# A two-layer block (masked chunk attention, then top-2 of 8 experts): new order of head, tail and experts, relus and the choice in PSUM, GpSimd's additions and subtractions in pieces of 256 columns

## The chip, the cores and the metric

The kernel runs on all 8 NeuronCores of one Trainium2 chip. Each core takes one of the 8 batch elements (1024 rows of 128 numbers) and the whole of the adjacency matrix and the weights; nothing passes between cores. The metric is device microseconds (us) of the slowest core. A core has five instruction queues that run in order and wait on semaphores: TensorE (PE in the profile), VectorE (DVE), ScalarE (ACT), GpSimd (POOL) and SyncE (SP), the last of which only starts DMA transfers here.

## The reference, cut to what matters

```python
x = x + gnn(layernorm(x), adj)          # x: (8, 1024, 128)
x = x + ffn(layernorm(x))

def gnn(x, adj):                        # 4 heads of 32; 8 chunks of 128 keys
    q, k, v = x @ Wq.T + bq, x @ Wk.T + bk, x @ Wv.T + bv
    scores = einsum('bhnd,bhjcd->bhnjc', q, k_chunks) / sqrt(32)
    scores = where(mask == 0, -10, clip(scores, -10, 10))
    attn = softmax(scores, axis=-1)     # within each chunk of 128 keys
    ctx = einsum('bhnjc,bhjcd->bhnd', attn, v_chunks)     # chunks are summed
    out = ctx @ Wo.T + bo + x
    return layernorm(out) * gamma + beta

def ffn(x):                             # 8 experts of 256 hidden units
    logits = x @ Wg + bg + bias
    combine = softmax over the top 2 logits, 0 for the other experts
    h = relu(einsum('td,edh->teh', x, W1) + b1)
    y = einsum('teh,ehd->ted', h, W2) + b2
    return einsum('ted,te->td', y, combine)
```

All experts are computed for all rows, and the weights of the choice are multiplied in.

## The kernel before

The 1024 rows are split in two halves of 512 (`QC`), called half 0 and half 1. Every engine's program is written out by hand in the order in which it runs, and semaphores (`wait_ge`, `then_inc`) tie the engines together; there is no scheduler, so the order of the lines is the order of the work.

**Head.** The rows are normalised, transposed by TensorE and projected to q and k. To have full precision at the matmul's fast rate, q and k are split into an upper part (ScalarE, `upper_part`) and a lower one (VectorE, `lower_part`), and turned into zero-padded stacks, one per head. For columns 0 to 511 TensorE turns them (`turn_heads`) and ScalarE and VectorE copy them from PSUM (`copy_stack`). For columns 512 to 1023 the parts go out to memory and come back as the stacks by DMA (`stack_end` in SyncE's program): k's second half is needed from chunk 4 of the attention on, q's from chunk 8 on. VectorE also turns each piece of the adjacency matrix, 8 pieces of two chunks, into a bound for the clip (`make_bound`).

**Attention.** It runs over 16 chunks g (8 per half of the rows). For each, TensorE computes `scores`, two pairs of heads, VectorE clips and masks them (`clip`), ScalarE takes the exponential (`exp`), TensorE sums it (`sums`, tile `pden`) and multiplies by v (`context`, tile `pctx`), ScalarE turns the sum to its inverse by Ln and Exp (`ln_sums`, `one_over_sums`), VectorE multiplies (`normalise`, tile `part_ctx`) and GpSimd adds it up (`add_context`, tile `ctxs`). The steps of later lines trail by `LAG_...` chunks. Once half 0 is done, its output projection, two LayerNorms (`residual`, `stats2`, `centre`, `stats3`, `norm3`) and the transpose of its rows (`turn_x2`, `copy_x2`) are strewn among the last chunks.

**Choice.** `choose(c, i)` on VectorE computes for half c, in 12 short steps over 32 or 256 columns, how many experts have a larger logit, and from that the two weights; ScalarE gives one exponential in the middle (`exp_difference`). TensorE transposes the weights (`turn_comb`), and ScalarE copies them (`copy_comb`). The weights of experts 0 and 1 are spread over all partitions by a matmul (`spread_weight`), those of experts 2 to 7 by DMA through memory (`spread_weights`, tile `spread`).

**Experts.** n counts 16 pairs of half and expert. For each, TensorE computes the hidden units in two halves k of 128 (`up`, six matmuls of 512 columns into `scores`, two sets of banks), ScalarE applies bias and relu (`relu`, into SBUF tiles), VectorE multiplies by the weight of the choice (`weighted`), ScalarE rounds the product to its upper part (`upper_hidden`, `hid_hi`), and GpSimd or VectorE subtracts for the lower part (`lower_hidden`, `hid_lo`: both halves by GpSimd for n up to 6, from n = 7 the second one by VectorE). TensorE's `down` is six more matmuls and adds up in one bank. The LayerNorms and the choice of half 1 run between the experts of half 0. `lower_x2` gives the lower part of the transposed rows, for half 1 on GpSimd.

In the program of GpSimd, `weight_parts` splits W1 (4 pieces) and W2 (4 more) in the same way into upper and lower parts.

## Time and profile before

| | us |
|---|---|
| median of 3 runs | 155.8 (154.32 to 157.1) |
| the profiled execution, whole | 155.98 |
| its span on the slowest core, core 2, first to last instruction | 154.2 |
| spans of all cores | 149.2 to 154.2 |
| busy: TensorE | 131.3 (85%) |
| busy: VectorE | 125.5 (81%) |
| busy: ScalarE | 102.9 (67%) |
| busy: GpSimd | 85.8 (56%) |

The rows of the profile are those of core 2, the slowest. Busy time is an average over stages: head to about 19 us, attention to about 87, choice and experts from there to 151, and the last output transfer to the end. No engine is busy all the time, and the engine that the others wait for changes from stage to stage.

### The profile page before, as it was taken

How to read it: one execution, taken by the hardware profiler on the slowest of the kernel's cores; microseconds unless marked ns; L12 is line 12 of the kernel's file. 1: busy time of each engine (PE TensorE's matmuls, PEld its weight loads, DVE VectorE, ACT ScalarE, POOL GpSimd, SP SyncE). 2: the span in 40 equal slices, each digit the busy share in tenths (PEclk: the TensorE clock that was granted, in tenths of full speed). 3: DMA queues.
4: the chain of work that ended last, by engine and by line, in shares of the span. 5: the costliest groups of instructions: out<-in, count | busy, mean ns of one | idle time of the engine just before them, and what ended most of it. 6: DMA issues, size and time to landing. Idle time of an engine off the chain costs nothing.

```text
span 154.2 us, 2131 instructions; the slowest of 8 cores (149.2 to 154.2 us)
## 1 busy us (share of the span) xinstructions
PE 131.3 (85%) x670; PEld 74.6 (48%) x670; DVE 125.5 (81%) x218; ACT 102.9 (67%) x166; POOL 85.8 (56%) x79
## 2 busy tenths in 40 slices
PE   5976899929999997996599969898978889999951
PEld 5954664222342332532112646465765557878640
DVE  1388899729599999999995582999999977999960
ACT  3125589944598896886488545779747699687711
POOL 7200999401775398935734242668996576636730
PEclk9999999975899999999959999999999999999985
DMA  4999313895999100000000000870000008600001
GB/s 89 225 288 333 141 60 134 187 245 201 215 210 348 47 0 0 2 0 0 4 0 0 0 2 9 166 242 0 0 2 0 0 25 206 254 0 0 2 0 68
DMA packets 6555, 14.29 MB, mean 93 GB/s; under 512 B 752, under 2 KB 1408, under 8 KB 6416
## 3 DMA queue, kind: packets, MB, share of 16 engines
q1 hardware_dynamic: 6256, 13.68, 30.9%
q10 hardware_dynamic: 288, 0.48, 1.9%
q8 instruction: 5, 0.08, 0.2%
q14 instruction: 6, 0.05, 0.1%
HBM read 12.55 MB, written 1.61 MB: 92 GB/s over the span
## 4 chain that ended last, share of the span: by engine, by line
PE 34%; DVE 23%; DMA 14%; issue 14%; POOL 7%; ACT 5%; SPq 2%; ACTq 0%; DVEq 0%; POOLq 0%
DVE clipped L867 7%; DMA adj<-in_adj 7%; PE scores L587 6%; POOL hid_lo L421 6%; PE pden L486 5%; DMA stack_k<-qk_parts 5%; PE pctx L496 5%; PE scores L476 4%; PE pden L623 3%; DVE weighted L1059 3%; DVE st L894 2%; DMA qk_parts<-k_hi 2%; PE pden L626 2%; DVE part_ctx L882 2%; ACT rden L701 1%
## 5 line engine op out<-in xcount | busy, mean ns | idle before, releaser
L421 POOL TENSOR_TENSOR hid_lo<-weighted,hid_hi 128x512 fp32r<-128x512 f32 x23 | 34.4, 1509 | 18.4 <-ACT hid_hi L773 18.4
L688 ACT ACTIVATE probs<-clipped 128x1024 f32<-128x1024 f32 x32 | 33.6, 1053 | 15.5 <-DVE clipped L867 15.4
L867 DVE SCALAR_TENSOR_TENSOR clipped<-scores,adj 128x1024 f32<-128x1024 f32 x32 | 37.7, 1213 | 6.3 <-PE scores L476 5.4
L339 POOL TENSOR_TENSOR ctxs<-ctxs,part_ctx 128x512 f32<-128x512 f32 x14 | 19.7, 1408 | 25.5 <-DVE part_ctx L882 25.3
L476 PE MATMUL scores<-stack_q,stack_k 128*128 128x512 f32 x64 | 22.5, 455 | 8.3 <-DVE clipped L867 4.6
L1059 DVE TENSOR_TENSOR weighted<-relu,spread 128x512 f32<-128x512 f32 x24 | 26.4, 1145 | 0.8 <-DMA spread<-comb_rows_dram 0.8
L773 ACT ACTIVATE hid_hi<-weighted 128x512 fp32r<-128x512 f32 x32 | 19.1, 632 | 6.8 <-DVE weighted L1059 6.6
L476 PEld LDWEIGHTS scores<-stack_q,stack_k 128*128 128x128 f32 x64 | 11.0, 201 | 24.3 <-DVE clipped L867 15.8
L765 ACT ACTIVATE relu<-scores,consts 128x512 f32<-128x512 f32 x32 | 20.2, 684 | 2.8 <-PE scores L587 2.8
L486 PE MATMUL pden<-probs,ones 128*32 128x512 f32 x128 | 18.8, 661 | 0.3 <-ACT lnden L695 0.3
L496 PE MATMUL pctx<-probs,v 128*32 128x512 f32 x128 | 18.4, 650 | 0.0
L587 PE MATMUL scores<-x_hi,w_hi 128*128 128x512 f32 x32 | 13.1, 409 | 0.0
L587 PE MATMUL scores<-x_lo,w_hi 128*128 128x512 f32 x32 | 12.7, 396 | 0.0
L587 PE MATMUL scores<-x_hi,w_lo 128*128 128x512 f32 x32 | 12.6, 395 | 0.0
L346 POOL TENSOR_TENSOR w_lo<-w_raw,w_hi 128x512 fp32r<-128x512 f32 x8 | 10.6, 1330 | 0.7
L882 DVE TENSOR_TENSOR part_ctx<-pctx,rden 128x512 f32<-128x512 f32 x14 | 9.5, 682 | 1.1 <-issue 1.1
L701 ACT ACTIVATE rden<-lnden 128x512 f32<-128x512 f32 x16 | 9.9, 620 | 0.1
L496 PEld LDWEIGHTS pctx<-probs,v 128*32 128x32 f32 x128 | 4.3, 118 | 11.3 <-issue 10.1
L695 ACT ACTIVATE lnden<-pden 128x512 f32<-128x512 f32 x16 | 9.3, 583 | 0.5 <-PE pden L486 0.5
L626 PE MATMUL pctx<-hid_lo,w_hi 128*128 128x512 f32 x16 | 6.7, 439 | 2.5 <-POOL hid_lo L421 2.5
L534 PE MATMUL misc<-ident 128*128 128x128 f32 x44 | 7.2, 340 | 1.6 <-POOL ident L367 1.6
L1067 DVE TENSOR_TENSOR hid_lo<-weighted,hid_hi 128x512 fp32r<-128x512 f32 x9 | 7.8, 875 | 0.2 <-ACT hid_hi L773 0.2
(160 smaller groups left out, 202.9 us busy)
## 6 DMA issues: line engine op xcount, KB each, us to landing
adj<-in_adj SPq DMA_DIRECT2D x8, 512.0 KB, 10.7
spread<-comb_rows_dram SPq DMA_DIRECT2D x12, 256.0 KB, 6.0
w_raw<-in_w SPq DMA_DIRECT2D x1, 1024.0 KB, 13.9
...
```

Source lines behind the costliest of these rows:

```text
L339: pool.tensor_tensor(ctxs[qc][:, :], ctxs[qc][:, :], part_ctx[g % 2][:, :], ALU.add).then_inc(s_add, 1)
L421: pool.tensor_tensor(hid[n % HIDS][1][:, k, :], act_m[n % HIDS][:, k, :], hid[n % HIDS][0][:, k, :].bitcast(F32), ALU.subtract).then_inc(( ...
L476: q = pe.matmul(sc[pair][:, i, :], stack[1][:, h, P * k:P * (k + 1)], stack[0][:, h, QC * qc:QC * (qc + 1)], start=True, stop=True)
L486: q = pe.matmul(pden[DH * h:DH * (h + 1), :], ones[:, :], probs[g % 3][:, h, :], start=True, stop=True)
L496: q = pe.matmul(pctx[g % 2][DH * h:DH * (h + 1), :], v[:, k, DH * h:DH * (h + 1)], probs[g % 3][:, h, :], start=True, stop=True)
L587: q = pe.matmul(sc[n % 2][:, k, :], w[:, e, cols], x[:, :], start=(at == 0), stop=(at == 2))
L688: act.activation(probs[g % 3][:, heads, :], clipped[g % 2][:, heads, :], ACT.Exp, scale=CLIP / HALF)\
L765: act.activation(act_r[n % 2][:, k, :], sc[n % 2][:, k, :], ACT.Relu, bias=b1[:, e * HC + k:e * HC + k + 1]).then_inc(s_relu, 1)
L773: act.activation(hid[n % HIDS][0][:, k, :], act_m[n % HIDS][:, k, :], ACT.Copy).then_inc(s_hh, 1)
L867: dve.scalar_tensor_tensor(out=clipped[g % 2][:, heads, :], in0=sc[pair][:, :, :], scalar=-HALF, in1=bound[:, qc, k, :].unsqueeze(1).to_br ...
L882: dve.tensor_tensor(out[:, :], pctx[g % 2][:, :], rden[g % 2][:, :], ALU.mult).then_inc(s_pc, 1)
L1059: dve.tensor_tensor(act_m[n % HIDS][:, k, :], act_r[n % 2][:, k, :], weight, ALU.mult)\
```

## The change

Six things are done, all of them by hand in the order of the programs or in the place of a tile.

1. **Head.** VectorE does q's lower part ahead of the first `make_bound` and moves the second `make_bound` into chunk 0 (`BOUND_AT` sets the others). TensorE computes the scores of the first pair of heads of chunk 0 ahead of the last `turn_heads`, and projects k's second half (now to `pctx0`) ahead of the scores of the second pair; ScalarE takes its upper part ahead of the first exponential, and VectorE its lower part after one clip and not three. SyncE waits until k's stack has come back before it starts the next loads, and the loads of W2 and of the adjacency matrix change places.
2. **End of the attention.** TensorE transposes half 0's rows one chunk earlier and puts the sums and the context of the last chunk behind `up(0)`. ScalarE takes the inverse of chunk 12's sums ahead of the second exponential of chunk 15, and copies the transposed rows right behind that exponential.
3. **Choice.** The logits are written twice, to SBUF and to PSUM, and `before`, `rank` and what was kept of `chosen` lie in the PSUM bank `misc`. There are 13 steps, 6 of them ahead of the exponential (5 before).
4. **Relus.** For experts 2 to 7 of each half ScalarE writes the relu back to the banks of `scores`, and VectorE reads it there. So `up(n)` waits for `weighted` of n - 2 (semaphore `s_m`), half by half, where it waited for the relu of n - 2.
5. **Order among the experts.** The first two `weighted` come ahead of `residual(1)`. The LayerNorms and the choice of half 1 come one or two experts later, and so do its transposes, gates and copies.
6. **GpSimd's pieces.** `add_context`, the subtraction of `weight_parts` and `lower_hidden` are each two instructions of 256 columns, one behind the other, where they were one of 512. `lower_x2` stays whole.

The warm-up of TensorE has 19 matmuls for 22.

```diff
-BEFORE_EXP, AFTER_EXP, TOP_STEPS = 5, 6, 12
+BEFORE_EXP, TOP_STEPS = 6, 13
-BOUND_AT = (2, 4, 6, 7, 9, 10)
+RELU_IN_PSUM = (*range(2, E), *range(E + 2, NQ * E))
+BOUND_AT = (0, 1, 2, 5, 7, 9, 10)
...
+        logit_bank, rank, kept = (misc[:, TC * E * n:TC * E * (n + 1)].rearrange("p (n e) -> p n e", n=TC) for n in (1, 2, 3))
+        before = misc[:, TC * E * 4:TC * E * (4 + E)].rearrange("p (n e f) -> p n e f", e=E, f=E)
...
+        def relu_of(n, k):
+            return (sc if n in RELU_IN_PSUM else act_r)[n % 2][:, k, :]
...
             stack_end(1, 3, s_stk)
+            sp.wait_ge(s_stk, STACK_LOADS * 16)
             load_adj(4)
             load_w2(0)
             load_w2(1)
             stack_end(0, 4, s_stq)
-            for i in range(5, ADJ_LOADS):
-                load_adj(i)
+            load_adj(5)
             load_w2(2)
             load_w2(3)
+            for i in range(6, ADJ_LOADS):
+                load_adj(i)
...
-                pool.tensor_tensor(hid[n % HIDS][1][:, k, :], act_m[n % HIDS][:, k, :], hid[n % HIDS][0][:, k, :].bitcast(F32),
-                                   ALU.subtract).then_inc((s_hl0, s_hl1)[k], 1)
+                for half in range(2):
+                    cols = slice(QC // 2 * half, QC // 2 * (half + 1))
+                    q = pool.tensor_tensor(hid[n % HIDS][1][:, k, cols], act_m[n % HIDS][:, k, cols],
+                                           hid[n % HIDS][0][:, k, cols].bitcast(F32), ALU.subtract)
+                q.then_inc((s_hl0, s_hl1)[k], 1)
...
-                if n >= 2:
+                if n >= 2 and n - 2 not in RELU_IN_PSUM:
                     pe.wait_ge(s_relu, HC * (n - 1))
...
-                for k in range(HC):
+                for k in halves:
+                    if n - 2 in RELU_IN_PSUM:
+                        pe.wait_ge(s_m, HC * (n - 2) + k + 1)
...
             up(0)
+            sums(G - 1)
+            context(G - 1)
             up(1)
             turn_comb(0)
-            up(2)
+            up(2, (0,))
             for e in range(SPREAD_PE):
                 spread_weight(0, e)
+            up(2, (1,))
             out_project(1)
...
-                act.activation(act_r[n % 2][:, k, :], sc[n % 2][:, k, :], ACT.Relu,
+                act.activation(relu_of(n, k), sc[n % 2][:, k, :], ACT.Relu,
...
-                dve.tensor_tensor(act_m[n % HIDS][:, k, :], act_r[n % 2][:, k, :], weight, ALU.mult)\
+                dve.tensor_tensor(act_m[n % HIDS][:, k, :], relu_of(n, k), weight, ALU.mult)\
...
-                if n == 4:
+                if n == 6:
                     for step in range(BEFORE_EXP):
                         choose(1, step)
-                if n == 5:
+                if n == 7:
                     for step in range(BEFORE_EXP, TOP_STEPS):
                         choose(1, step)
```

VectorE in the head, from the last normalised rows to the second half of k, before. The tile `adj` is what `make_bound` writes.

```order
L855 TENSOR_SCALAR adj<-adj 128x1024 x2
L835 SCALAR_TENSOR_TENSOR q_lo<-pctx,consts,q_hi 128x512
L835 SCALAR_TENSOR_TENSOR k_lo<-scores,consts,k_hi 128x512
L849 TENSOR_TENSOR out_bias<-misc,rows 128x128
L842 TENSOR_SCALAR stack_q<-scores 128x512
L842 TENSOR_SCALAR stack_k<-pctx 128x512
L842 TENSOR_SCALAR stack_q<-scores 128x512
L842 TENSOR_SCALAR stack_k<-pden 128x512
L867 SCALAR_TENSOR_TENSOR clipped<-scores,adj 128x1024 x3
L835 SCALAR_TENSOR_TENSOR k_lo<-misc,consts,k_hi 128x512
```

The same stretch of VectorE's program now.

```order
L866 SCALAR_TENSOR_TENSOR q_lo<-pctx,consts,q_hi 128x512
L886 TENSOR_SCALAR adj<-adj 128x1024
L866 SCALAR_TENSOR_TENSOR k_lo<-scores,consts,k_hi 128x512
L873 TENSOR_SCALAR stack_q<-scores 128x512
L873 TENSOR_SCALAR stack_k<-pctx 128x512
L880 TENSOR_TENSOR out_bias<-misc,rows 128x128
L873 TENSOR_SCALAR stack_q<-scores 128x512
L873 TENSOR_SCALAR stack_k<-pden 128x512
L898 SCALAR_TENSOR_TENSOR clipped<-scores,adj 128x1024
L866 SCALAR_TENSOR_TENSOR k_lo<-pctx,consts,k_hi 128x512
```

The two bounds ahead of `q_lo` became one behind it, and the second `k_lo` stands behind one clip where it stood behind three.

TensorE at the end of the attention, before: the last sums and contexts, the transpose of half 0's rows (`misc<-ident,x`), the gates (`misc<-consts,x2s`) and the first matmul of `up(0)`.

```order
L476 MATMUL scores<-stack_q,stack_k 128x512 x4
L486 MATMUL pden<-probs,ones 32x512 x4
L496 MATMUL pctx<-probs,v 32x512 x4
L486 MATMUL pden<-probs,ones 32x512 x4
L496 MATMUL pctx<-probs,v 32x512 x4
L515 MATMUL misc<-ident,x 128x128 x4
L486 MATMUL pden<-probs,ones 32x512 x4
L496 MATMUL pctx<-probs,v 32x512 x4
L522 MATMUL misc<-consts,x2s 128x8 x4
L587 MATMUL scores<-x_hi,w_hi 128x512
```

The same stretch now, from the sums of chunk 13 to the first matmul behind the last context.

```order
L535 MATMUL misc<-ident,x 128x128 x4
L506 MATMUL pden<-probs,ones 32x512 x4
L516 MATMUL pctx<-probs,v 32x512 x4
L542 MATMUL misc<-consts,x2s 128x8 x4
L611 MATMUL scores<-x_hi,w_hi 128x512
L611 MATMUL scores<-x_hi,w_lo 128x512
L611 MATMUL scores<-x_lo,w_hi 128x512
L611 MATMUL scores<-x_hi,w_hi 128x512
L611 MATMUL scores<-x_hi,w_lo 128x512
L611 MATMUL scores<-x_lo,w_hi 128x512
L506 MATMUL pden<-probs,ones 32x512 x4
L516 MATMUL pctx<-probs,v 32x512 x4
```

The transpose moved ahead of the sums of chunk 14, and those of chunk 15 moved from ahead of the gates to behind `up(0)`.

VectorE among the experts of half 0, before, with the buffers' numbers: `weighted` of experts 2 to 4, and the start of the choice of half 1.

```order
L1059 TENSOR_TENSOR weighted2<-relu0,spread 128x512 x2
L926 TENSOR_SCALAR x2<-pden,mv3,rstd3 128x128 x4
L1059 TENSOR_TENSOR weighted0<-relu1,spread 128x512 x2
L1059 TENSOR_TENSOR weighted1<-relu0,spread 128x512 x2
L951 TENSOR_TENSOR logit<-misc,gate_bias 128x32
L954 TENSOR_TENSOR x2<-logit 128x256
```

The same now, up to expert 6 and the start of that choice.

```order
L1090 TENSOR_TENSOR weighted2<-scores0,spread 128x512 x2
L948 SCALAR_TENSOR_TENSOR pden<-pden,rstd2,xall 128x128 x4
L925 BN_STATS st3<-pden 128x6 x4
L929 BN_AGGR mv3<-st3 128x2 x4
L1090 TENSOR_TENSOR weighted0<-scores1,spread 128x512 x2
L957 TENSOR_SCALAR x2<-pden,mv3,rstd3 128x128 x4
L1090 TENSOR_TENSOR weighted1<-scores0,spread 128x512 x2
L1090 TENSOR_TENSOR weighted2<-scores1,spread 128x512 x2
L1090 TENSOR_TENSOR weighted0<-scores0,spread 128x512 x2
L981 TENSOR_TENSOR logit<-misc,gate_bias 128x32
L981 TENSOR_TENSOR misc<-misc,gate_bias 128x32
L984 TENSOR_TENSOR misc<-misc,logit 128x256
```

The LayerNorm's second part stands behind `weighted` of expert 2, the choice behind that of expert 6 where it stood behind that of expert 4, and `weighted` reads the relu from the banks of `scores`.

## Rows read from the trace of the kernel before

**Rows 1.** Stretches: start:end, length; busy us by engine; PEclk granted clock; DMA.
```profile
core 2: us, PE busy (x) PEld busy (x) DVE busy (x) ACT busy (x) POOL busy (x), PEclk, DMA share, GB/s
31.00:41.00 10.00, 7.25 (x28) 2.83 (x32) 5.11 (x7) 4.87 (x7) 2.81 (x3) 0.66 0.82 224
97.00:125.00 28.00, 24.30 (x102) 16.50 (x103) 27.29 (x57) 20.63 (x40) 21.75 (x16) 1.00 0.20 56
125.00:145.00 20.00, 20.00 (x86) 15.44 (x85) 18.57 (x22) 16.82 (x31) 11.33 (x8) 1.00 0.30 93
```

**Rows 2.** Timeline of chunks 4 and 5: start, us; in brackets idle before, releaser.
```profile
33.75 2.04 PE L476 MATMUL scores<-stack_q,stack_k 128*128 128x512 f32 x4 [3.16 <-DMA stack_k<-qk_parts]
35.07 2.36 DVE L867 SCALAR_TENSOR_TENSOR clipped<-scores,adj 128x1024 f32<-128x1024 f32 x2 [3.09 <-PE scores L476]
...
40.43 1.23 DVE L867 SCALAR_TENSOR_TENSOR clipped<-scores,adj 128x1024 f32<-128x1024 f32 x1 [1.80 <-PE scores L476]
```

**Rows 3.** Timeline of the head and chunk 0.
```profile
11.55 0.69 ACT L671 ACTIVATE q_hi<-pctx,consts 128x512 fp32r<-128x512 f32 x1 [0.87 <-PE pctx L441]
...
13.23 0.69 DVE L855 TENSOR_SCALAR adj<-adj 128x1024 f32<-128x1024 int32 x1 [0.51 <-DMA adj<-in_adj]
13.84 0.74 DVE L835 SCALAR_TENSOR_TENSOR q_lo<-pctx,consts,q_hi 128x512 fp32r<-128x512 f32 x1
...
18.80 3.52 DVE L867 SCALAR_TENSOR_TENSOR clipped<-scores,adj 128x1024 f32<-128x1024 f32 x3
...
22.23 0.74 DVE L835 SCALAR_TENSOR_TENSOR k_lo<-misc,consts,k_hi 128x512 fp32r<-128x512 f32 x1
```

**Rows 4.** Timeline of SyncE's queue: when each transfer was issued.
```profile
23.00 0.33 SPq L260 DMA_DIRECT2D qk_parts<-k_lo  x1
25.05 1.75 SPq L265 DMA_DIRECT2D stack_k<-qk_parts  x4
```

**Rows 5.** Groups by line: count, busy us, mean ns of one, idle before.
```profile
L421 POOL TENSOR_TENSOR hid_lo<-weighted,hid_hi 128x512 fp32r<-128x512 f32 x23 | 34.4, 1509 | 18.4 <-ACT hid_hi L773 18.4
L1059 DVE TENSOR_TENSOR weighted<-relu,spread 128x512 f32<-128x512 f32 x24 | 26.4, 1145 | 0.8 <-DMA spread<-comb_rows_dram 0.8
...
L1059 DVE TENSOR_TENSOR weighted<-relu,pctx 128x512 f32<-128x512 f32 x6 | 3.8, 677 | 0.3 <-ACT relu L765 0.3
```

**Rows 6.** Timeline of one collision, near the last expert.
```profile
144.33 1.78 POOL L421 TENSOR_TENSOR hid_lo<-weighted,hid_hi 128x512 fp32r<-128x512 f32 x1 [1.13 <-ACT hid_hi L773]
...
144.88 1.78 DVE L1059 TENSOR_TENSOR weighted<-relu,spread 128x512 f32<-128x512 f32 x1
```

**Rows 7.** One step of the choice, both halves: ns min/median/max.
```profile
L954 DVE TENSOR_TENSOR x<-logit x2: 426/850/1273, 87.3 to 111.6; 128x256 f32<-128x256 f32 x2
```

**Rows 8.** Timeline of GpSimd: two-input instructions of three sizes.
```profile
15.62 2.40 POOL L387 TENSOR_TENSOR xn<-xn,out_bias 128x1024 f32<-128x1024 f32 x1 [8.85 <-DVE out_bias L849]
...
20.32 0.20 POOL L400 TENSOR_TENSOR gate_bias<-rows 128x8 f32<-128x8 f32 x1
...
21.19 1.29 POOL L346 TENSOR_TENSOR w_lo<-w_raw,w_hi 128x512 fp32r<-128x512 f32 x1
```

**Rows 9.** Timeline of TensorE from the choice to the last matmul.
```profile
91.45 0.62 PE L528 MATMUL misc<-ident,comb 128*40 128x128 f32 x4 [1.52 <-DVE comb L980]
...
124.66 0.50 PE L626 MATMUL pctx<-hid_lo,w_hi 128*128 128x512 f32 x1 [0.45 <-POOL hid_lo L421]
...
148.39 0.50 PE L626 MATMUL pden<-hid_lo,w_hi 128*128 128x512 f32 x1 [1.73 <-DVE hid_lo L1067]
...
150.03 1.05 PE L626 MATMUL pden<-hid_lo,w_hi 128*128 128x512 f32 x2
```

**Rows 10.** Timeline: first weighted; rows of half 1 sent out, weights back.
```profile
95.86 1.28 DVE L1059 TENSOR_TENSOR weighted<-relu,pctx 128x512 f32<-128x512 f32 x2
...
122.96 0.28 SPq L293 DMA_DIRECT2D comb_rows_dram<-comb_rows  x1
...
129.74 2.39 DVE L1059 TENSOR_TENSOR weighted<-relu,spread 128x512 f32<-128x512 f32 x2 [0.83 <-DMA spread<-comb_rows_dram]
```

More of the change, by code:

```diff
@@ L350, in weight_parts @@
                 pool.wait_ge(s_w2[i] if second else s_w1, 16)
-                experts = slice(W_EXPERTS * i, W_EXPERTS * (i + 1))
-                into_parts(w_raw[:, experts, :], [part[:, experts, :] for part in w_parts[second]], n)
+                experts = range(W_EXPERTS * i, W_EXPERTS * (i + 1))
+                upper, lower = w_parts[second]
+                both = slice(W_EXPERTS * i, W_EXPERTS * (i + 1))
+                pool.tensor_scalar(upper[:, both, :], w_raw[:, both, :], 1.0, 0.0, ALU.mult, ALU.add).then_inc(s_wp, 1)
+                pool.wait_ge(s_wp, 2 * n + 1)
+                for e in experts:
+                    q = pool.tensor_tensor(lower[:, e, :], w_raw[:, e, :], upper[:, e, :].bitcast(F32), ALU.subtract)
+                q.then_inc(s_wp, 1)
             def pick_rows():
@@ L547, in _ @@
             turn_heads(0, 1)
+            scores(0, 0)
             pe.wait_ge(s_Te, 2)
@@ L550, in _ @@
             turn_heads(1, 1)
-            for i in range(G + LAG_PV):
+            project(1, 1, pctx[0])
+            scores(0, 1)
+            for i in range(1, G + LAG_PV):
                 if i < G:
@@ L1068, in lower_hidden @@
                                   ALU.subtract).then_inc(s_hl1d, 1)
-            residual(1)
             for n in range(NQ * E + 1):
@@ L1077, in _ @@
                 if n == 0:
+                    residual(1)
                     stats2(1)
```

121 lines of the change are left out of this document (63 added, 58 removed).

## The prediction

> **What bounds the kernel now.** I read the stretches first, then the chain of waits to see who ends them, then the timeline at each, and last the groups by line for durations. Three things are to be seen.
>
> First, the attention stands still at chunk 4. TensorE waits 3.16 us for k's stack to come back by DMA, VectorE waits 3.09 us behind it, and when the work returns TensorE's granted clock is low (0.66 on average from 31 to 41 us, so between its two levels of 1.2 and 2.4 GHz). The scores take 2.04 us for four, and VectorE waits another 1.80 us for the next ones [rows 1, 2].
>
> Second, from 97 to 125 us VectorE is the bound: 27.29 of 28.00 us busy. From 125 to 145 TensorE is (20.00 of 20.00, 86 matmuls, so 0.233 us each) [rows 1].
>
> Third, much of VectorE's time there is not work. `weighted` takes 677 ns when its weight lies in PSUM and 1145 ns on average when relu and weight both lie in SBUF [rows 5]. The collision shows why: GpSimd's subtraction starts at 144.33 and ends at 146.11, `weighted` starts in its middle, at 144.88, and ends at 146.66, so 0.55 us after GpSimd's end, though it needs only 0.68 us [rows 6]. An instruction of VectorE with both inputs in SBUF waits until GpSimd's has ended, and the other way round: GpSimd's 512 columns take 1.29 us alone [rows 8] and 1.51 on average among the experts [rows 5]. The same step of the choice takes 0.43 us undisturbed and 1.27 us among the experts [rows 7].
>
> **The change part by part.** The sum is made against the profiled execution's 155.98 us (span 154.2 and 1.8 around it), which is 0.2 above the median of 155.8.
>
> *Head and k.* `q_lo` starts at 13.84 because VectorE waits for the second piece of the adjacency matrix and turns it first; q's upper part is ready at 11.55 + 0.69 = 12.24 [rows 3]. So `q_lo` starts 1.6 us earlier. The first clip does not move as much: the copies of the stacks ahead of it wait for TensorE's turns, and I follow these to a start at about 18.4 (18.80 now). k's second half gains more: its projection moves ahead of the second pair's scores, and `k_lo` behind one clip instead of three, to about 19.7 (22.23 now [rows 3]). The store of `k_lo` (23.00) and the loads of the stack (25.05) [rows 4] then start 2.5 us earlier, at 22.5. SyncE's new wait holds back the next piece of the matrix and W2; queued behind it are q's stores too, but chunk 8 and GpSimd's split of W2 need these 10 us later, which covers them. The stack takes at most 33.75 - 25.05 = 8.7 us [rows 2, 4], now with other loads beside it. With that it is there at 31.2; alone it should take less.
>
> Who is last then? VectorE has 8 clips of 1.17 us (3.52 for three [rows 3]), three bounds of 0.69, two lower parts of 0.74 and one `normalise` (0.68, as `weighted` in PSUM [rows 5]) ahead of chunk 4's clip: 13.6 us, so chunk 4 starts at 18.4 + 13.6 = 32.0, and k is there before. That is 3.1 us ahead of 35.07. TensorE does not stand still, so its clock should stay up; then chunk 5 follows after 2.36 + 0.68 = 3.0 us, at 35.1, ahead of 40.43 [rows 2] by 5.3. One bound, which was between these two, has moved ahead, and is in both sums. Collisions of the three bounds with GpSimd's split of W1 may cost up to 0.5 us each. I take **4.5 us**, with bounds 3.5 and 5.3. From chunk 5 on nothing is taken out of VectorE's row, and the gain lasts.
>
> *End of the attention and the choice.* (From here times are in the old trace's clock, before the 4.5 us are subtracted.) The transposes and gates come an estimated 1.8 us earlier by the order. But ScalarE has the choice's exponential behind the Ln and Exp of chunk 15, and these now wait for sums that run behind `up(0)`, so part of it is given back. The steps that meet GpSimd no longer wait for it, since one input is in PSUM. I put TensorE's transpose of the weights at 90.4 (91.45 now [rows 9]). `weighted` no longer waits for the output projection and its residual: after transpose, copy and spread it can start at 92.4 (95.86 now [rows 10]).
>
> *Relus in PSUM.* 24 `weighted` have now one input in SBUF: 0.68 instead of 1.145 us [rows 5], 24 x 0.47 = 11 us off VectorE. Writing the relu to PSUM is not in the trace; ScalarE's cost is taken as unchanged, between 0.1 us less and 0.1 us more each, and ScalarE has 7 of 28 us free [rows 1].
> The Trainium skill ("VectorE: DVE Perf Modes", The TRN2 errata) speaks against PSUM as a source: 120 cycles of fixed cost against 58 from SBUF, estimated 65 ns more. The 677 ns of the form with one input in PSUM [rows 5] do not show it. With it the three `weighted` on the path would add 0.2 us and the sum would be 145.2.
>
> The price is a wait: `up(n + 1)` now waits for `weighted(n - 1)`. It bites where VectorE is late. Weights 2 to 7 come back 129.74 - 122.96 = 6.8 us after the rows go out [rows 10]; these go out at about 92.4, so `weighted` of expert 2 starts at 99.2 and `up(4)` at 99.9, where TensorE is free at 98.4: 1.5 us lost. A LayerNorm stands in front of `weighted` of expert 3: 0.9 us lost (estimate by the order). The later choice of half 1 makes TensorE wait some 0.5 us ahead of its transposes.
>
> *GpSimd's pieces.* 8 columns take 0.20 us, 512 take 1.29 and 1024 take 2.40 [rows 8]: 2.2 ns a column and 0.18 us fixed. A piece of 256 takes 0.74, a pair 1.47. That is 0.18 us more than 1.29 but less than the 1.51 it takes now with collisions. For experts 0 to 6 GpSimd has four pieces, 2.94 us, against 12 matmuls, 12 x 0.233 = 2.79: up to 7 x 0.15 = 1.0 us, partly in the waits above. `add_context` and W1's and W2's pieces are hidden: GpSimd has the most idle time of the four.
> The Trainium skill ("GPSIMD Engine Reference", Elementwise - side-by-side cycle accounting) gives about 2.6 cycles an element at 1.2 GHz and 4497 ns for 2048 columns, so an estimated 0.06 us of fixed cost. By that a pair costs 1.23 us, GpSimd never paces the experts, and the sum would be 144.
>
> *Sum of the experts.* From the transpose of the weights at 91.45 to the last matmul's end at 150.03 + 1.05 = 151.1 [rows 9] are 59.6 us. The matmuls in it need some 49.0: 84 of `up` and 96 of `down` at 0.233 are 41.9, the rest, an estimated 7, is transposes, gates, spreads, projection and the biases. 10.6 us are waits. I walked through the new order with the durations above: `down` of expert 6 and the spread behind it end at 120.8 (now 124.66 + 0.50 = 125.2 [rows 9]). From there TensorE has no wait left: the 1.73 us ahead of 148.39 and the slow matmuls behind it (1.05 for two [rows 9]) come from a `weighted` of 1.78 [rows 6] that becomes 0.68. The end is at 144.0, 7.1 us earlier. For some 20 hand-overs that a walk makes too tight I take 0.6 off: **6.5 us**, with bounds 1.5 (below, where the collisions stay) and 10.6 + 1.0 (no wait at all).
>
> In all 4.5 + 6.5 = 11.0, and 155.98 - 11.0 gives **145.0 us**. Three warm-up matmuls fewer end before the first rows are ready, and cost nothing unless the clock falls.
>
> **The rivals.**
> *k's gain doesn't come:* the stack takes over 9.5 us, or the clock falls at another pause. For it: the clock was low behind this pause; against it: the 0.8 us of room above. Only some 1 us of the 4.5 would be left: 148.5.
> *The banks tie TensorE to VectorE:* if `weighted` stays near 1.1 us, or ScalarE's write to PSUM is slow, each `up` waits for it, and of the 6.5 us only 1.5 stay: 150.0. For it: two sets of banks are all the buffer that is left. Against it: 677 ns with one input in PSUM.
> *Slower:* GpSimd becomes the bound in experts 0 to 6, 28 pieces in a row there. It decides from 0.74 + 11/28 = 1.13 us a piece. If a piece cost as much as the whole, 1.29, the loss would be 28 x 0.55 = 15.4 us, so 160.4. Against it: 8 columns take 0.20 us.
> *It doesn't do what it says:* the waits change names, as GpSimd takes the place of VectorE and the choice comes later: 154.
>
> **How the numbers follow.** Forecast 145.0: 0.72, by itself 140 to 149. k fails: 0.08 (148.5). Banks: 0.10 (150.0). No effect: 0.06 (154). Slower: 0.04 (160.4). The range reaches to the second rival and, below, to near the bounds 5.3 and 10.6: **140 to 150.5**; outside are 0.10 of rivals and a tenth of the forecast. Within 2% of the old time (152.7 to 158.9) is about what a measurement can tell from no change. Faster 0.90, same 0.06, slower 0.04.
>
> **What would show it.** Right: the first scores of chunk 4 without a DMA in front, and a clock of 1.00 there; `weighted` from `scores` near 0.68 us; pieces of 0.74; no wait of over a microsecond near the last expert; the choice of half 1 without steps of 1.2 us. Wrong: `weighted` over 0.9 us, TensorE waiting for `weighted` in front of most `up`, pieces near 1 us, or a second pause in the attention where the clock falls.

## The result and the profile after

| | before | after |
|---|---|---|
| median (us) | 155.25 (154.32 to 157.1, 4 runs) | 145.66 (144.91 to 146.66, 4 runs) |
| profiled execution, whole | 155.98 | 146.66 |
| its span, slowest core | 154.2 (core 2) | 144.9 (core 6) |
| spans of all cores | 149.2 to 154.2 | 140.0 to 144.9 |
| busy TensorE, VectorE, GpSimd | 131.3, 125.5, 85.8 | 125.6, 109.7, 90.0 |

The ratio is 0.9405, 95% interval 0.9314 to 0.9496: 9.2 us off, 7.8 to 10.7. Forecast were 145.0. The sum came out, in part by luck: two of its terms did not, and their errors have opposite signs. Medians are over all runs; ratios compare undisturbed executions alone, and as the profiles of `relu_only`, `head_only`, `k_late` and `best` come from a slower state, in which some cores show a lower granted clock, the text reads waits and order from them and not how long the whole took.

**Stretches** of core 6 after, with the columns of [rows 1]: chunks 4 and 5, chunks 6 to 10, the experts of half 0, those of half 1.

```profile
core 6: us, PE busy (x) PEld busy (x) DVE busy (x) ACT busy (x) POOL busy (x), PEclk, DMA share, GB/s
29.00:36.00 7.00, 6.40 (x48) 2.23 (x44) 7.00 (x8) 6.38 (x10) 1.98 (x4) 1.00 0.79 213
36.00:60.00 24.00, 19.99 (x128) 6.67 (x120) 19.35 (x23) 17.79 (x25) 17.40 (x24) 0.93 0.51 137
92.00:118.00 26.00, 24.02 (x113) 18.18 (x111) 18.17 (x56) 19.88 (x39) 20.83 (x29) 1.00 0.21 61
118.00:138.00 20.00, 20.00 (x87) 15.71 (x87) 16.47 (x24) 17.57 (x33) 12.23 (x16) 1.00 0.34 94
```

Around chunk 4 VectorE now works all the time and the granted clock is 1.00 (0.66 before). In the experts of half 0 VectorE is busy 18.17 of 26 us, where it was 27.29 of 28; TensorE has the least idle time of the four. But from 36 to 60 us VectorE is busy for 19.35 us only, and the clock is 0.93.

**VectorE's timeline** of core 6, chunks 4, 5, 8 and 9 (answers to [rows 2]).

```profile
32.23 2.35 DVE L898 SCALAR_TENSOR_TENSOR clipped<-scores,adj 128x1024 f32<-128x1024 f32 x2
...
35.12 2.36 DVE L898 SCALAR_TENSOR_TENSOR clipped<-scores,adj 128x1024 f32<-128x1024 f32 x2
...
48.30 0.69 DVE L886 TENSOR_SCALAR adj<-adj 128x1024 f32<-128x1024 int32 x1 [3.91 <-DMA adj<-in_adj]
48.91 2.35 DVE L898 SCALAR_TENSOR_TENSOR clipped<-scores,adj 128x1024 f32<-128x1024 f32 x2
...
51.78 2.34 DVE L898 SCALAR_TENSOR_TENSOR clipped<-scores,adj 128x1024 f32<-128x1024 f32 x2
```

Chunk 4 starts 2.8 us earlier than on core 2 before and chunk 5 5.3 us, without a wait. Then VectorE waits 3.91 us for a piece of the matrix: its `make_bound` for chunks 10 and 11 stands ahead of chunk 8's clip. Chunk 9, which started at 53.5 before, is only 1.7 us ahead.

**SyncE's queue** of core 6 after shows why that piece is late (answers to [rows 4]).

```profile
19.71 0.33 SPq L265 DMA_DIRECT2D qk_parts<-k_lo  x1
20.80 1.75 SPq L270 DMA_DIRECT2D stack_k<-qk_parts  x4
28.53 0.35 SPq L259 DMA_DIRECT2D adj<-in_adj  x1
...
30.61 0.95 SPq L265 DMA_DIRECT2D qk_parts<-q_lo  x1
36.56 1.75 SPq L270 DMA_DIRECT2D stack_q<-qk_parts  x4
38.35 0.43 SPq L259 DMA_DIRECT2D adj<-in_adj  x1
```

k's stack goes out 4.2 us earlier, and nothing else is issued until it is there, 7.7 us later, at 28.53. Behind it the piece of the matrix is issued at 38.35 (39.27 before): 0.9 us earlier, for a VectorE that comes to it 5.7 us earlier (at 44.4 us, 50.05 before).

**Groups by line** of core 6 after (answers to [rows 5]; the third is ScalarE's relu into PSUM, the fourth its relu into SBUF), and the choice's step of [rows 7] in a fence of its own.

```profile
L440 POOL TENSOR_TENSOR hid_lo<-weighted,hid_hi 128x256 fp32r<-128x256 f32 x46 | 34.7, 790 | 13.8 <-ACT hid_hi L804 13.8
L1090 DVE TENSOR_TENSOR weighted<-scores,spread 128x512 f32<-128x512 f32 x24 | 15.3, 682 | 3.3 <-ACT scores L796 2.5 <-DMA spread<-comb_rows_dram 0.8
L796 ACT ACTIVATE scores<-scores,consts 128x512 f32<-128x512 f32 x24 | 14.9, 663 | 3.3 <-PE scores L611 3.3
L796 ACT ACTIVATE relu<-scores,consts 128x512 f32<-128x512 f32 x8 | 5.0, 682 | 0.9 <-PE scores L611 0.8
```

```profile
L984 DVE TENSOR_TENSOR misc<-misc,logit x2: 432/432/432, 83.8 to 110.0; 128x256 f32<-128x256 f32 x2
```

`weighted` takes 682 ns for 1145, and the step 0.43 us in both halves.

**TensorE's timeline** of core 6 from the choice to the end (answers to [rows 9]).

```profile
88.77 0.62 PE L548 MATMUL misc<-ident,comb 128*40 128x128 f32 x4 [0.45 <-DVE comb L1011]
...
97.50 0.50 PE L611 MATMUL scores<-x_hi,w_hi 128*128 128x512 f32 x1 [0.89 <-DVE weighted L1090]
...
101.05 0.50 PE L611 MATMUL scores<-x_hi,w_hi 128*128 128x512 f32 x1 [0.55 <-DVE weighted L1090]
...
139.11 0.73 PE L651 MATMUL pden<-hid_lo,w_hi 128*128 128x512 f32 x2 [0.20 <-POOL hid_lo L440]
...
140.95 0.73 PE L651 MATMUL pden<-hid_lo,w_hi 128*128 128x512 f32 x2 [0.19 <-POOL hid_lo L440]
```

Two `up` wait for `weighted`, as foreseen, and the last matmul ends at 141.7 (151.1 before).

**All cores.** The page shows the slowest core. The same places in the timelines of all eight (us): how long VectorE waits ahead of chunk 4 and chunk 8 (a dash is under 0.4), and when chunk 12 starts. The last column is the kernel `w2_late` of the experiments.

| core | before: ahead of 4 | before: chunk 12 | after: ahead of 8 | after: chunk 12 | `w2_late`: chunk 12 |
|---|---|---|---|---|---|
| 0 | 0.61 | 61.7 | 0.77 | 59.6 | 59.5 |
| 1 | 0.95 | 63.9 | 0.80 | 61.2 | 59.0 |
| 2 | 3.09 | 64.8 | 1.30 | 60.2 | 59.6 |
| 3 | 0.86 | 64.7 | - | 58.3 | 58.3 |
| 4 | 1.02 | 64.2 | 0.44 | 59.5 | 59.4 |
| 5 | 0.91 | 62.5 | 3.07 | 62.8 | 58.5 |
| 6 | 2.77 | 63.9 | 3.91 | 63.1 | 59.0 |
| 7 | 2.46 | 62.0 | - | 58.6 | 60.0 |

The wait of 3.09 us that I read as the kernel's is the longest of eight: three cores waited 2.5 to 3.1 us ahead of chunk 4, the other five 1.0 at most. After, no core waits ahead of chunk 4, and the late load strikes ahead of chunk 8, hardest on cores 5 and 6, of which 6 was among the three before. Chunk 12 starts 4.0 us earlier on the median core (63.9 to 59.9), and 1.7 us earlier on the slowest.

### The profile page after: what moved, and what is told of

It is laid out like the page before. It is cut to its first block, busy times and chain, and to the rows that moved or that the text cites. A ratio compares the mean times of both kernels' runs of the same rounds, so it can differ in the third digit from the quotient of the medians.

```text
span 144.9 us, 2169 instructions; the slowest of 8 cores (140.0 to 144.9 us)
## 1 busy us (share of the span) xinstructions
PE 125.6 (87%) x664; PEld 73.3 (51%) x664; DVE 109.7 (76%) x220; ACT 101.9 (70%) x166; POOL 90.0 (62%) x124
## 4 chain that ended last, share of the span: by engine, by line
PE 30%; DVE 20%; DMA 17%; issue 11%; ACT 9%; POOL 7%; SPq 2%; POOLq 1%; ACTq 0%; DVEq 0%
DVE clipped L898 8%; DMA adj<-in_adj 7%; POOL hid_lo L440 6%; PE scores L611 6%; PE misc L554 5%; DMA qk_parts<-q_hi 5%; DMA stack_k<-qk_parts 4%; PE scores L496 3%; ACT hid_hi L804 3%; PE pden L506 3%; DVE st L925 2%; DVE weighted L1090 2%; PE pctx L648 2%; DMA qk_parts<-k_lo 1%; PE misc L542 1%
## 5 line engine op out<-in xcount | busy, mean ns | idle before, releaser
L440 POOL TENSOR_TENSOR hid_lo<-weighted,hid_hi 128x256 fp32r<-128x256 f32 x46 | 34.7, 790 | 13.8 <-ACT hid_hi L804 13.8
L348 POOL TENSOR_TENSOR ctxs<-ctxs,part_ctx 128x256 f32<-128x256 f32 x28 | 21.4, 785 | 17.8 <-DVE part_ctx L913 17.6
L496 PE MATMUL scores<-stack_q,stack_k 128*128 128x512 f32 x64 | 21.6, 440 | 9.1 <-DVE clipped L898 7.6
L804 ACT ACTIVATE hid_hi<-weighted 128x512 fp32r<-128x512 f32 x32 | 18.4, 636 | 0.0
L506 PE MATMUL pden<-probs,ones 128*32 128x512 f32 x128 | 17.9, 633 | 0.0
L1090 DVE TENSOR_TENSOR weighted<-scores,spread 128x512 f32<-128x512 f32 x24 | 15.3, 682 | 3.3 <-ACT scores L796 2.5
L796 ACT ACTIVATE scores<-scores,consts 128x512 f32<-128x512 f32 x24 | 14.9, 663 | 3.3 <-PE scores L611 3.3
L516 PE MATMUL pctx<-probs,v 128*32 128x512 f32 x128 | 16.9, 601 | 0.0
L368 POOL TENSOR_TENSOR w_lo<-w_raw,w_hi 128x256 fp32r<-128x256 f32 x16 | 12.7, 816 | 0.7
L886 DVE TENSOR_SCALAR adj<-adj 128x1024 f32<-128x1024 int32 x8 | 6.8, 845 | 3.9 <-DMA adj<-in_adj 3.9
L365 POOL TENSOR_SCALAR w_hi<-w_raw 128x512 fp32r<-128x512 f32 x8 | 5.4, 673 | 5.2 <-DMA w_raw<-in_w 5.2
```

The lines of the kernel that those rows point to most:

```text
L348: q = pool.tensor_tensor(ctxs[qc][:, cols], ctxs[qc][:, cols], part_ctx[g % 2][:, cols], ALU.add)
L368: q = pool.tensor_tensor(lower[:, e, :], w_raw[:, e, :], upper[:, e, :].bitcast(F32), ALU.subtract)
L440: q = pool.tensor_tensor(hid[n % HIDS][1][:, k, cols], act_m[n % HIDS][:, k, cols], hid[n % HIDS][0][:, k, cols].bitcast(F32), ALU.subtract)
L496: q = pe.matmul(sc[pair][:, i, :], stack[1][:, h, P * k:P * (k + 1)], stack[0][:, h, QC * qc:QC * (qc + 1)], start=True, stop=True)
L506: q = pe.matmul(pden[DH * h:DH * (h + 1), :], ones[:, :], probs[g % 3][:, h, :], start=True, stop=True)
L516: q = pe.matmul(pctx[g % 2][DH * h:DH * (h + 1), :], v[:, k, DH * h:DH * (h + 1)], probs[g % 3][:, h, :], start=True, stop=True)
```

## The experiments

Ratios are to the kernel before, timed beside it on the same chip; the changed kernel's is 0.9405.

**Relus back in SBUF**, all else as changed.

```diff
-RELU_IN_PSUM = (*range(2, E), *range(E + 2, NQ * E))
+RELU_IN_PSUM = ()
```

> The changed kernel with every relu in SBUF again, all else kept. Theory A (the experts' gain is the collision that is gone): weighted goes from 0.68 to 1.1 us or so, some 10 us more of VectorE's time between 92 and 138 us, where it has about 11 us free, unevenly: 3 to 6 us slower, 149 to 152. Theory B (the experts' gain comes from the new order and the pieces): within 1 us of the changed kernel, 145 to 146.5.

152.45 us, ratio 0.9759 (0.9672 to 0.9846): 3.5% of 156 or 5.5 us slower than the changed kernel. A holds, at the upper edge of its range. Groups of the slowest core:

```profile
L440 POOL TENSOR_TENSOR hid_lo<-weighted,hid_hi 128x256 fp32r<-128x256 f32 x46 | 43.5, 975 | 12.0 <-ACT hid_hi L804 12.0
...
L1090 DVE TENSOR_TENSOR weighted<-relu,spread 128x512 f32<-128x512 f32 x24 | 21.8, 950 | 2.4 <-POOL hid_lo L440 2.2
```

Both sides of the collision pay: VectorE 24 x 0.27 = 6.5 us, GpSimd 46 x 0.185 = 8.5 us. The Trainium skill ("SBUF — State Buffer", Who interferes with whom) states this rule: the two engines share a pair of ports that is an exclusive lock; a VectorE instruction with two SBUF inputs contends with a GpSimd instruction that reads SBUF, and one with at most one SBUF input, outside the modes that use two ports, does not. This trace agrees: the same line takes 950 ns here and 682 with the relu in PSUM.

**Relus in PSUM alone**, on the kernel before.

```diff
+RELU_IN_PSUM = (*range(2, E), *range(E + 2, NQ * E))
...
-                if n >= 2:
+                if n >= 2 and n - 2 not in RELU_IN_PSUM:
                     pe.wait_ge(s_relu, HC * (n - 1))
...
+                    if n - 2 in RELU_IN_PSUM:
+                        pe.wait_ge(s_m, HC * (n - 2) + k + 1)
```

(and the tile in `relu` and `weighted`.)

> The kernel before the change with one part of the change alone: the relus of the same 12 experts stay in PSUM, with the wait of up for weighted that this needs. Theory A (the relus are the experts' gain, whatever stands around them): 10 us off VectorE's row, of which the experts give back 4 to 6: 149.5 to 152. Theory B (the relus need the other parts, as GpSimd's whole pieces, the choice in SBUF and the old order pace the experts without them): 0 to 2 us, 153 to 156.

158.95 us, ratio 1.0143 (1.0052 to 1.0233): 2.2 us slower than the kernel before. A is refuted, and B's range is exceeded: alone, this part does harm. Yet `weighted` is as fast as promised (680 ns x24). TensorE and VectorE of core 1:

```profile
100.06 0.50 PE L593 MATMUL scores<-x_hi,w_hi 128*128 128x512 f32 x1 [3.35 <-DVE weighted L1065]
...
113.82 0.50 PE L593 MATMUL scores<-x_hi,w_hi 128*128 128x512 f32 x1 [1.56 <-DVE weighted L1065]
```

```profile
95.79 1.13 DVE L912 SCALAR_TENSOR_TENSOR pden<-pden,mv,rows 128x128 f32<-128x128 f32 x4
96.96 1.13 DVE L923 SCALAR_TENSOR_TENSOR pden<-pden,rstd,xall 128x128 f32<-128x128 f32 x4
98.13 0.89 DVE L900 BATCH_NORM_STATS2 st<-pden 128x6 f32<-128x128 f32 x4
99.05 0.38 DVE L904 BATCH_NORM_AGGREGATE mv<-st 128x2 f32<-128x6 f32 x4
99.35 1.26 DVE L1065 TENSOR_TENSOR weighted<-scores,spread 128x512 f32<-128x512 f32 x2
```

`up(4)` needs the bank that `weighted` of expert 2 frees, and ahead of that stand 3.6 us of LayerNorm in one piece. The waits of 3.3 and 1.56 us stand on all eight cores. Behind them the granted clock falls (core 1: 0.72 from 100 to 106 us, where the kernel before has 1.00), and its mean over the cores and the executions behind the ratio is 0.965, against 0.982 for the kernel before; how much of the 2.2 us is wait and how much clock, no run separates. With the relu in SBUF the bank was free once ScalarE had read it, and VectorE could be late.

**The same, and the new order of the experts.**

```diff
-            residual(1)
...
                 if n == 0:
+                    residual(1)
                     stats2(1)
                 if n == 1:
                     centre(1)
+                if n == 2:
                     norm2()
                     stats3(1)
-                if n == 2:
+                if n == 3:
                     norm3(1)
-                if n == 4:
+                if n == 6:
                     for step in range(BEFORE_EXP):
...
-                if n == 5:
+                if n == 7:
```

(with the moves on the other engines that belong to it.)

> The kernel before the change with two parts of the change: the relus of 12 experts in PSUM, and the experts' new order (the output projection's residual behind the first weighted, the LayerNorm of half 1 in four places instead of two, gates, choice, transposes and spread of half 1 two experts later). Head, loads, GpSimd's pieces and the choice's tiles stay as before. Theory A (relus in PSUM need an order in which no long piece of VectorE's work stands ahead of a weighted): the waits of 3.35 and 1.56 us for weighted go, and the experts gain 4 to 6.5 us: 149.5 to 152. Theory B (the order is not it; the choice's tiles and the pieces are): still 156 to 159.

152.58 us, ratio 0.9812 (0.9749 to 0.9875). A's mechanism holds, its time does not: 2.9 us off (1.9 to 3.9), where A had 4 to 6.5. The order makes it 5 us better than the relus alone, and the mean granted clock is back at 0.982. Expert 4's `up` on core 1:

```profile
97.42 0.50 PE L593 MATMUL scores<-x_hi,w_hi 128*128 128x512 f32 x1 [0.86 <-DVE weighted L1067]
```

The 3.35 us have become 0.86 (up to 1.84 on other cores). So relus and order are one change in two parts. The order without the relus was not run on the kernel before; `relu_sbuf`, which has it with all else but the relus, is only 0.5% below the new head alone (0.9759 against 0.9812), within the intervals.

**GpSimd's hidden lower parts in one piece.**

```diff
-                for half in range(2):
-                    cols = slice(QC // 2 * half, QC // 2 * (half + 1))
+                for part in range(1):
+                    cols = slice(QC // 1 * part, QC // 1 * (part + 1))
```

> The changed kernel with GpSimd's hidden lower parts in one piece of 512 columns again; its other pieces stay. Theory A (with one input of weighted in PSUM the pieces no longer matter to VectorE): GpSimd's pair of 1.47 becomes 1.29, the last experts' 1.88 less, and the time is the same or up to 1 us less: 144.7 to 146. Theory B (short holds of the shared port are part of the gain): VectorE's own lower parts, which still have both inputs in SBUF, and the choice's steps wait longer, and the run is 1 us or more slower, 146.7 to 148.

145.33 us, ratio 0.9304 (0.925 to 0.9357). A: not slower. It is 0.3 us faster by the medians and 1.6 us by the ratios, whose intervals overlap. The groups of this kernel:

```profile
L440 POOL TENSOR_TENSOR hid_lo<-weighted,hid_hi 128x512 fp32r<-128x512 f32 x23 | 30.0, 1323 | 17.1 <-ACT hid_hi L804 17.1
L1098 DVE TENSOR_TENSOR hid_lo<-weighted,hid_hi 128x512 fp32r<-128x512 f32 x9 | 10.4, 1159 | 0.7 <-ACT hid_hi L804 0.5
```

The whole piece takes 1.32 us (1.51 before the change; also 1.32 in `relu_only`, so the collisions with `weighted` are gone) against 2 x 0.79 for the pair. What the pieces take from GpSimd, 4.7 us, they give VectorE only in part (9 x 0.265 = 2.4 us), and the time shows no gain from either.

**The choice's tiles in SBUF.**

```diff
-        logit_bank, rank, kept = (misc[:, TC * E * n:TC * E * (n + 1)].rearrange("p (n e) -> p n e", n=TC) for n in (1, 2, 3))
-        before = misc[:, TC * E * 4:TC * E * (4 + E)].rearrange("p (n e f) -> p n e f", e=E, f=E)
+        logit_bank, rank, kept = (sb(name, [P, TC, E])[:, :, :] for name in ("logit_bank", "rank", "kept"))
+        before = sb("before", [P, TC, E, E])[:, :, :, :]
```

> The changed kernel with the choice's intermediate tiles (logits' copy, differences, rank, kept) in SBUF again, in the new order and with the same steps. Theory A (the choice in PSUM is worth something): steps with two inputs in SBUF take up to 1.1 us again where GpSimd is at work, half 0's end comes about 0.5 us later and half 1's 2 us, which TensorE waits for: 0.5 to 2 us slower, 146.2 to 147.7. Theory B (the choice lies beside other work): within 0.4 us of the changed kernel.

146.79 us, ratio 0.9404 (0.934 to 0.9469), the changed kernel's own ratio: B. The step of [rows 7] takes 0.77 and 0.81 us in the two halves, where it took 0.43 and 1.27 before the change. That the longer of the two is shorter now fits the new order and the pieces, by which it would meet GpSimd less, but no run separates these. TensorE waits 0.9 us for the choice of half 1 and not 0.54, and a loss of up to 1 us would still lie within the interval.

**The new head alone**, on the kernel before: SyncE's list with its wait, `BOUND_AT`, and the moves of point 1 on TensorE, ScalarE and VectorE, as in the diff of the change.

```diff
+            scores(0, 0)
             pe.wait_ge(s_Te, 2)
             pe.wait_ge(s_ob, 1)
             turn_heads(1, 1)
+            project(1, 1, pctx[0])
+            scores(0, 1)
...
-                if i == 1:
-                    lower_part(1, 1, misc, 3)
+                if i == 0:
+                    lower_part(1, 1, pctx[0], 3)
```

> The kernel before the change with the new head alone: SyncE's list with its wait, the places of the bounds, k's second half ahead of the second pair's scores and behind one clip, the lower parts ahead of the first bound. End of the attention, choice, experts and GpSimd's pieces stay as before. Theory A (as predicted: chunk 4's pause goes for good): 3.5 to 5.3 us faster, 150.5 to 152.3. Theory B (the slowest core gives most of it back, since the wait for the loads comes again at chunk 8): 1 to 2.5 us faster, 153.3 to 154.8.

152.93 us, ratio 0.9812 (0.9758 to 0.9867): 2.9 us faster, 2.1 to 3.8. Between the two: less than the 4.5 us that I gave it, more than the slowest core's 1.7. In its profile five cores wait 0.4 to 2.0 us ahead of chunk 8 for the same piece of the matrix, as B has it.

**k's lower part one chunk later.**

```diff
-                if i == 0:
+                if i == 1:
                     lower_part(1, 1, pctx[0], 3)
```

> The changed kernel with the lower part of k's second half one chunk later in VectorE's row, behind the first pair of chunk 1, some 3 us; nothing else moves. Theory A (as predicted: what chunk 4 gains lasts): k's stack comes at 31.5 or later, chunk 4 waits 1.5 to 3.5 us, and the run is 2.5 to 4.5 us slower: 148 to 150. Theory B (what chunk 4 gains is mostly waited for at chunk 8, since q's stores and loads and the matrix come as late as before): chunk 4 waits, chunk 8 no longer does, and the run is 0 to 1.5 us slower: 145.7 to 147.2.

148.93 us, ratio 0.9466 (0.9375 to 0.9558): by the centres of the ratios 1.0 us slower than the changed kernel, which the intervals do not tell from nothing. That is B's size, but not B's way: no core waits ahead of chunk 4, and on six of eight chunk 8 waits longer. SyncE's queue and VectorE of core 6:

```profile
22.91 0.33 SPq L265 DMA_DIRECT2D qk_parts<-k_lo  x1
23.28 3.37 SPq L270 DMA_DIRECT2D stack_k<-qk_parts  x4
30.99 0.35 SPq L259 DMA_DIRECT2D adj<-in_adj  x1
```

```profile
48.78 0.69 DVE L886 TENSOR_SCALAR adj<-adj 128x1024 f32<-128x1024 int32 x1 [4.15 <-DMA adj<-in_adj]
```

The stack was there at 30.99 and chunk 4 could bear it. What k's lateness moved was SyncE's wait, and with it every load behind.

**The bound for chunks 10 and 11 behind chunk 8.**

```diff
-BOUND_AT = (0, 1, 2, 5, 7, 9, 10)
+BOUND_AT = (0, 1, 2, 5, 8, 9, 10)
```

> The changed kernel with one number moved: VectorE turns the sixth piece of the adjacency matrix (for chunks 10 and 11) behind chunk 8 and no longer ahead of it. Theory A: the 3.9 us that VectorE waits at 44.4 us are a wait for a piece that chunk 8 does not need. Chunk 8's scores are ready at about 45.7, so its clips start there and not at 48.91; with normalise they end at 48.7, when the piece has landed (48.3), and chunk 9 starts at about 49.4 and not 51.78. The granted clock behind (0.81 from 48 to 57 us) stays near 1. That is 2.4 to 3.2 us: about 143. Rival B: the loads themselves are the limit, and the same time is lost at the next piece (chunk 10 or 12): 145.7 within 0.7.

146.5 us, ratio 0.9372 (0.9303 to 0.9442): B. The wait for the matrix is gone, and on the slowest core q's own stack, issued just ahead of it, takes its place (TensorE, then VectorE, of core 1):

```profile
46.40 1.16 PE L496 MATMUL scores<-stack_q,stack_k 128*128 128x512 f32 x4 [2.91 <-DMA stack_q<-qk_parts]
```

```profile
47.24 2.36 DVE L898 SCALAR_TENSOR_TENSOR clipped<-scores,adj 128x1024 f32<-128x1024 f32 x2 [2.93 <-PE scores L496]
```

**SyncE's list as before the change.**

```diff
-            sp.wait_ge(s_stk, STACK_LOADS * 16)
...
-            load_adj(5)
+            for i in range(5, ADJ_LOADS):
+                load_adj(i)
             load_w2(2)
             load_w2(3)
-            for i in range(6, ADJ_LOADS):
-                load_adj(i)
```

> The changed kernel with SyncE's list as it was before the change: no wait behind k's stack, and the last three pieces of the matrix ahead of the last two of W2. Theory A (the wait starves the queues): k's stack takes 1 to 2 us longer beside other loads, up to 30.5 us, which chunk 4 still bears, but the matrix, W2 and then q's stores and loads come several us earlier, so the wait of 3.9 us ahead of chunk 8 goes: 2 to 3 us faster, about 143. Theory B (the wait is what gives chunk 4 its stack in time): k's stack comes at 31 or later, TensorE stands still at chunk 4 again, and the run is 1 to 3 us slower than the changed kernel, 147 to 148.5.

147.21 us, ratio 0.9357 (0.9237 to 0.9477): by the centre neither A's gain nor B's loss, though the interval reaches the edge of both. Without its wait, k's stack still comes in time: ahead of chunk 4 and of chunk 8 no core waits for over 0.4 us. The time is lost a third time, on core 1 in GpSimd's row and then VectorE's:

```profile
49.40 0.62 POOL L363 TENSOR_SCALAR w_hi<-w_raw 128x512 fp32r<-128x512 f32 x1 [5.34 <-DMA w_raw<-in_w]
```

```profile
53.03 0.69 DVE L911 TENSOR_TENSOR part_ctx<-pctx,rden 128x512 f32<-128x512 f32 x1 [2.65 <-POOL ctxs L346]
```

GpSimd waits for a piece of W2 that nobody needs before 83 us, and `add_context`, for which VectorE waits, is queued behind it.

**W2 last, and its split later.**

```diff
-            sp.wait_ge(s_stk, STACK_LOADS * 16)
             load_adj(4)
-            load_w2(0)
-            load_w2(1)
             stack_end(0, 4, s_stq)
-            load_adj(5)
-            load_w2(2)
-            load_w2(3)
-            for i in range(6, ADJ_LOADS):
+            for i in range(5, ADJ_LOADS):
                 load_adj(i)
+            for i in range(W_PIECES):
+                load_w2(i)
...
-                if 4 <= i < 4 + W_PIECES:
-                    weight_parts(W_PIECES + i - 4)
-                if i == 11:
+                if 8 <= i < 8 + W_PIECES:
+                    weight_parts(W_PIECES + i - 8)
+                if i == 15:
```

> The changed kernel without SyncE's wait, with the matrix and q's stack ahead of all four pieces of W2, and GpSimd's split of W2 four chunks later (that of the second bias, too). Theory A (the order of the loads makes the pause ahead of chunk 8): no wait of over 0.5 us for the matrix, q's stack or GpSimd's additions on any of the 8 cores between 27 and 75 us; the slowest core gains 2 to 3 us: 142.5 to 143.7. Theory B (the sum of the bytes makes it, in whatever order): the wait comes back at another piece, 145 to 146.5.

A's mechanism holds: no core waits for a load between 27 and 75 us, and all start chunk 12 at 58.3 to 60.0 (last column of the table). A's time does not: 146.3 us, ratio 0.939 (0.9314 to 0.9466). TensorE of core 2, and the stretch behind its pause:

```profile
80.26 0.47 PE L607 MATMUL scores<-x_hi,w_hi 128*128 128x512 f32 x1 [0.40 <-issue]
...
81.92 1.94 PE L502 MATMUL pden<-probs,ones 128*32 128x512 f32 x8
83.63 1.73 PE L512 MATMUL pctx<-probs,v 128*32 128x512 f32 x8
```

```profile
core 2: us, PE busy (x) PEld busy (x) DVE busy (x) ACT busy (x) POOL busy (x), PEclk, DMA share, GB/s
...
81.50:85.50 4.00, 4.00 (x19) 0.80 (x18) 0.76 (x3) 1.54 (x4) 3.29 (x5) 0.57 0.00 0
```

I had moved the split of the second bias too far: `up(0)` waits for it (its last piece ends at 80.16 us), 0.40 us on every core. On cores 1, 2, 3 and 5 the granted clock falls behind that (0.57 above; 1.00 there in the changed kernel), and the choice, which hangs on chunk 15's sums, waits 3.2 to 3.8 us for its exponential; on the other four the clock stays at 1.00 and it waits 2.3 (1.7 in the changed kernel). That is 0.5 to 2 us of the gain that is missing. The rest may lie in the comparison: the profiled execution of the changed kernel (146.66 us), from which I took the pause, is the longest of its four, and `w2_late`'s profiled one (144.91) is 1.75 us shorter, about what 3.1 us at chunk 12 leave after 1.5 at the choice.

**All repairs together**: the loads of `w2_late`, the bias at chunk 11, the first `out_project` behind chunk 12's scores, and the choice's exponential ahead of chunk 15's Ln and Exp, with the transpose of the weights between the halves of expert 1. The edits beside those of `w2_late`:

```diff
+                if i == 12:
+                    out_project(0)
                 if LAG_PV <= i <= G:
                     sums(i - LAG_PV)
                     context(i - LAG_PV)
-                if i == 11:
-                    out_project(0)
...
-            up(1)
+            up(1, (0,))
             turn_comb(0)
+            up(1, (1,))
...
+                if i == G + 1:
+                    exp_difference(0)
                 if i >= LAG_LN:
                     ln_sums(i - LAG_LN)
...
-            exp_difference(0)
```

> The changed kernel with four repairs: SyncE without its wait and with W2 behind everything else; GpSimd's split of W2 four chunks later, its bias beside it, and the rows for the spread early; the first output projection behind chunk 12's scores; ScalarE's exponential of the choice ahead of the last Ln and Exp, with TensorE's transpose of the weights between the halves of expert 1. Theory A (loads, and the two waits of the choice, are what is left on the path): all cores reach the choice at about 80 (83.4 on the slowest core now), no pause at expert 0, the choice's end 1 us sooner: 3.5 to 5.5 us off, 140.5 to 142.5. Theory B (TensorE's clock and its own work take it back): 144 to 146.

> The kernel with the four repairs, and GpSimd's hidden lower parts in one piece of 512 columns again. Theory A (the pieces bring nothing once weighted has one input in PSUM): the same or up to 1 us less than with the pieces. Theory B (they do): 1 us or more slower.

143.18 us, ratio 0.9192 (0.9128 to 0.9256), and with whole pieces 142.1 us, ratio 0.9161 (0.9106 to 0.9216). Both beat the changed kernel, by 2.1 and 2.4% of the old time. The first came out a little above A's range; between the two there is no difference that these runs can tell, and no run separates the repairs. On the slowest core of the second the choice runs without a wait for ScalarE:

```profile
82.77 0.42 DVE L993 TENSOR_REDUCE misc<-misc 128x32 f32<-128x256 f32 x1
83.22 0.20 DVE L996 SCALAR_TENSOR_TENSOR misc<-misc,chosen 128x32 f32<-128x32 f32 x1
```

## Why the prediction was right, and where it was wrong

**Head and k: wrong, 4.5 us against 2.9 measured alone** (2.1 to 3.8, so below my lower bound of 3.5 by the centre). Chunks 4 and 5 start when forecast (32.0 and 35.1; 32.23 and 35.12 come), though by errors that cancel: the first clip starts at 17.81 us and not 18.4, k's stack goes out at 20.80 and not 22.5, and three bounds ahead of chunk 4 take 1.0 us each and not 0.69. What failed is the sentence on SyncE's wait: "queued behind it are q's stores too, but chunk 8 and GpSimd's split of W2 need these 10 us later, which covers them", and with it "the gain lasts". The cover is counted from the old start of chunk 8, but chunk 8 comes earlier by the very gain, and q's chain of store, load and matrix takes 17.7 us (30.61 to 48.30). `k_late`, `bound_later` and `old_loads` show it from three sides: whoever is let go early meets the next load; in `w2_late`, with another order of the loads, no core does. A second fault is of method: the pause of [rows 2] is the longest of eight, and five cores had 1.0 us or less of it to win. My rival "the clock falls at another pause" is what core 6 shows (granted clock 0.93 from 36 to 60 us). It came in part, as the head alone keeps 2.9 us where the rival left some 1. I gave it 0.08, too little.

**End of the attention and choice: right.** Chunk 12 is 1.64 us earlier on core 6; with that added back the transpose of the weights starts at 90.4 (forecast 90.4) and the first `weighted` at 92.2 (92.4). What is "given back" behind chunk 15's Ln and Exp is a wait of 1.71 us:

```profile
87.41 0.20 DVE L997 SCALAR_TENSOR_TENSOR misc<-misc,chosen 128x32 f32<-128x32 f32 x1 [1.71 <-ACT chosen L744]
```

**Relus: the mechanism right, the account too simple.** 682 ns for 0.68, and the relu into PSUM 19 ns shorter than into SBUF, within my 0.1. The Trainium skill ("ScalarE: Activation LUTs", Step-by-step: what each stage is for) says that ScalarE writes PSUM faster than SBUF, and 663 against 682 ns agree. The price at `up(4)`, `up(5)` and the choice is 0.89, 0.55 and 0.54 us (1.5, 0.9, 0.5 forecast). `up(4)` waits for the LayerNorm ahead of `weighted`, not for the spread, as I had it. But I booked "11 us off VectorE" to the relus, and `relu_only` shows that without the new order the banks' wait costs more than that brings. My rival of the banks was this mechanism, hung on the wrong condition: not a slow `weighted`, but one that stands behind other work.

**GpSimd's pieces: the price nearly right, the use misjudged.** 0.79 us a piece for 0.74, so a pair takes 1.58 and not 1.47. The 1.51 us to which I compared the pair was the collision's; with the relus in PSUM the whole takes 1.32. No `up` waits for GpSimd, so the 1.0 us did not come, and the pieces of `lower_hidden` gain nothing that `hid_whole` can find. The slower rival never came near its 1.13 us a piece.

**Sum of the experts: too small.** In the old clock (1.64 added) `down` of expert 6 and the spread end at 119.7 (forecast 120.8) and the last matmul at 143.3 (144.0 before the 0.6 that I took off). The term is 151.1 - 143.3 = 7.8 us and not 6.5; the allowance for tight hand-overs was not needed. 1.6 + 7.8 = 9.4 against 11.0 forecast, so the whole lies 1.6 us off in the profiled execution.

What stays open: the head alone and the relus with the new order give 2.9 us each, 5.8 of 9.2. The choice's tiles and the pieces of `lower_hidden`, taken out one at a time, are worth nothing measurable; the pieces of `add_context` and `weight_parts` were never taken out. The rest would then be the end of the attention, which no run took alone (2.0 us at the gates by the traces), and what the parts do together.
